# Five expert pieces split during the first three batches, and the entries looked up before the last down products

### What is the reference?

```python
x = x + tanh(g_xattn) * attention(layernorm(x), ctx, Wq, Wkv, Wout)   # 16 heads, 64 keys, causal
u = layernorm(x)
scores = softmax(u @ gate_w.T)                      # 8 experts
weights, idx = top_k(scores, 2)
y = sum over the 2 chosen e of weight_e * ((silu(u @ w1[e].T) * (u @ w3[e].T)) @ w2[e].T)
z = (silu(u @ ws1.T) * (u @ ws3.T)) @ ws2.T         # shared expert
x = x + tanh(g_ffn) * (y + z)
```

### What was edited?

Pieces 2 to 6 (the image) are loaded as float32 into `rows` during the first three iterations, split there by ScalarE and GpSimd, stored as float16 halves in DRAM, and loaded from there into their place in the last iteration. Pieces 0 and 1 are split in the last iteration, and pieces 7 to 15 go through six slots, of which two lie over xn2 and x2T; all loads are issued before SyncE counts the first add. In the last feed-forward the scalings of the one-hots follow each one-hot singly, the tiles' entries are found ahead of down products 1 to 3, and down 3 runs after the first rows have been turned. Smaller parts: the weights of the pairs are copied by ScalarE, the mask of the softmax has its own function ahead of the subtraction, and the factor 1/S_P of the softmax sums moved into the cast of the turned probabilities.

```diff
--- before.py
+++ after.py
@@ -79,6 +79,7 @@
...
+        image = nc.dram_tensor("image", (5 * P, HALF), F16)
...
@@ -250,20 +253,42 @@
         def x_tile(t):
             return x_sb[:, bass.ds(t * D, D)]
 
+        IMAGE = (2, 3, 4, 5, 6)
+        DIRECT = (0, 1)
+        STAGE = {0: 0, 1: 1, 7: 2, 8: 3, 9: 0, 10: 1, 11: 4, 12: 5, 13: 2, 14: 3, 15: 0}
+
...
+            if slot_ < 4:
+                return x_sb[:, slot_ * (HALF // 2):(slot_ + 1) * (HALF // 2)]
+            if slot_ == 4:
+                return xn2[:, 0:HALF // 2]
+            return x2T[:, :, :, :].rearrange("p h c t -> p (h c t)").bitcast(F32)[:, 0:HALF // 2]
+
+        def image_raw(n):
+            return rows[:, (n % 2) * (HALF // 2):(n % 2 + 1) * (HALF // 2)]
+
+        image_out = GT[:, :, :, :, :].rearrange("p s h c t -> p (s h c t)")
+        image_hi, image_lo = image_out[:, 0:HALF // 2], image_out[:, HALF // 2:HALF]
 
         def w_piece(k):
...
@@ -304,13 +329,12 @@
 
         PIECES = 2 * E
         PARTS = 4
-        LO_BY_POOL = (0, 1, 2, 4)
         HI_AT_TURN = {1: (20, 21), 2: (22, 23), 3: (24, 25), 4: (27, 28), 5: (30, 31)}
         HI_AT_END = {3: (26,), 4: (29,)}
         LO_FIRST = 7
...
@@ -369,42 +393,79 @@
                     sp.dma_start(xrows[bass.ds((4 * b + i) * P, P), :],
                                  xn2[:, i * D:(i + 1) * D]).then_inc(st_rows, 16)
 
+            def raw_of(k):
+                return experts[k // 2][:, (k % 2) * (HALF // 2):(k % 2 + 1) * (HALF // 2)]
+
+            def load_image_raw(n):
+                sp.dma_start(image_raw(n), raw_of(IMAGE[n])).then_inc(ld_raw[n % 2], 16)
+
+            def store_image(n):
+                sp.wait_ge(img_lo, PARTS * (n + 1))
+                sp.dma_start(image[n * P:(n + 1) * P, :], image_out[:, 0:HALF]).then_inc(st_img, 16)
+
+            def load_image(n):
+                sp.wait_ge(st_img, 16 * (n + 1))
+                whi, wlo = w_home(IMAGE[n])
+                for h, part_ in enumerate((whi, wlo)):
+                    sp.dma_start(part_, image[n * P:(n + 1) * P, h * (HALF // 2):(h + 1) * (HALF // 2)]).then_inc(ld_img, 16)
+
+            def load_piece(k):
+                if w_round(k) > 1:
+                    sp.wait_ge(w_split[w_slot(k)], PARTS * (w_round(k) - 1))
+                sp.dma_start(w_raw(k), raw_of(k)).then_inc(ld_w[w_slot(k)], 16)
+
+            sp.wait_ge(st_init, 32)
+            load_image_raw(0)
+            sp.wait_ge(shared_lo, 2)
+            load_image_raw(1)
+            store_image(0)
+            load_image_raw(2)
             store_rows(0)
-            for b in range(1, B - 1):
-                store_base(b - 1)
-                store_rows(b)
-
-
-            def load_pieces(lo, hi):
-                for k in range(lo, hi):
-                    s = w_slot(k)
-                    if w_round(k) > 1:
-                        sp.wait_ge(w_split[s], PARTS * (w_round(k) - 1))
-                    sp.dma_start(w_piece(k)[0], experts[k // 2][:, (k % 2) * (HALF // 2):(k % 2 + 1) * (HALF // 2)]
-                                 ).then_inc(ld_w[s], 16)
-
-            sp.wait_ge(st_base, 16 * PER * (B - 2))
-            load_pieces(0, 2)
-            store_base(B - 2, 0, 1)
-            load_pieces(2, 4)
-            store_base(B - 2, 1, PER)
-            sp.wait_ge(st_base, 16 * PER * (B - 1))
-            load_pieces(4, 10)
+            store_image(1)
+            load_image_raw(3)
+            store_base(0)
+            store_image(2)
+            load_image_raw(4)
+            store_rows(1)
+            store_image(3)
+            store_base(1)
+            sp.wait_ge(st_base, 16 * PER * 2)
+            load_piece(0)
+            load_piece(1)
+            sp.wait_ge(q_mm, NG * B)
+            load_image(0)
+            load_image(1)
+            store_image(4)
+            store_rows(2)
+            sp.wait_ge(s_mm, 2 * NT)
+            load_image(2)
+            load_image(3)
+            sp.wait_ge(turned, turn_no(B - 1, "p", 2)[0])
+            load_image(4)
+            store_base(2)
+            sp.wait_ge(st_base, 16 * PER * 3)
+            load_piece(7)
+            load_piece(8)
+            load_piece(9)
+            load_piece(10)
             store_rows(B - 1)
-            sp.wait_ge(st_init, 32)
+            sp.wait_ge(st_rows, 16 * NT)
+            sp.wait_ge(turned, turn_no(B, "x2", PER - 1)[0])
+            load_piece(11)
             sp.wait_ge(st_pairs, 16 * 2 * PER * (B - 1))
             sp.dma_start(listed[:, :, :].rearrange("p r c -> p (r c)"),
                          lists[:, :].rearrange("(p f) c -> p (f c)", p=P)).then_inc(ld_listed, 16)
+            sp.wait_ge(h_mm, NT)
+            load_piece(12)
             store_base(B - 1)
-            load_pieces(10, 14)
+            for k in range(13, PIECES):
+                load_piece(k)
             sp.sem_inc(landed, 1)
 
 
             for j in range(TILES):
                 sp.wait_ge(added[j % RING], 16 * (j // RING + 1))
                 sp.sem_inc(landed, 1)
-                if j < 2:
-                    load_pieces(14 + j, 15 + j)
 
 
         @block.gpsimd
...
@@ -501,24 +564,35 @@
                     nc.gpsimd.tensor_tensor(wlo[:, cols], raw[:, cols], whi[:, cols],
                                             ALU.subtract).then_inc(w_split[w_slot(k)], 1)
 
+            def image_rest(n):
+
+                pool.wait_ge(img_hi, n + 1)
+                size = HALF // 2 // PARTS
+                for q in range(PARTS):
+                    cols = slice(q * size, (q + 1) * size)
+                    nc.gpsimd.tensor_tensor(image_lo[:, cols], image_raw(n)[:, cols], image_hi[:, cols],
+                                            ALU.subtract).then_inc(img_lo, 1)
+
             def iteration(b, prev, nxt):
 
                 softmax_sub(b, 3)
+                if not nxt:
+                    split_piece(0)
+                elif prev is not None:
+                    image_rest(2 * b - 1)
                 for i in range(PER):
                     if not nxt and i == 3:
-                        split_piece(0)
+                        split_piece(1)
                     softmax_mul(b, i)
...
-                    split_piece(1)
-                    split_piece(2)
                 if prev is None:
                     power1(2)
                 elif nxt:
                     scatter_pairs(prev)
                 else:
                     scatter_pairs(prev, (0,))
-                    split_piece(4)
                 if nxt:
+                    softmax_mask(b + 1)
+                    image_rest(2 * b)
                     softmax_sub(b + 1, 0)
                 power2(b, 0)
...
@@ -654,11 +729,34 @@
             def split_piece(k):
                 raw, whi, _ = w_piece(k)
                 act.wait_ge(ld_w[w_slot(k)], 16 * w_round(k))
-                if k in LO_BY_POOL:
-                    hi(whi, raw, S_W)
-                    hi(raw, raw, S_W).then_inc(w_hi, 2)
+                hi(whi, raw, S_W).then_inc(w_hi, 2)
+
+            def direct_hi(k):
+                raw, whi, _ = w_piece(k)
+                act.wait_ge(ld_w[w_slot(k)], 16 * w_round(k))
+                hi(whi, raw, S_W)
+
+            def direct_scale(k):
+                raw = w_raw(k)
+                hi(raw, raw, S_W).then_inc(w_hi, 2)
+
+            def image_high(n):
+                act.wait_ge(ld_raw[n % 2], 16 * (n // 2 + 1))
+                if n == 0:
+                    act.wait_ge(shared_lo, 2)
                 else:
-                    hi(whi, raw, S_W).then_inc(w_hi, 2)
+                    act.wait_ge(st_img, 16 * n)
+                hi(image_hi, image_raw(n), S_W)
+
+            def image_scale(n):
+                hi(image_raw(n), image_raw(n), S_W).then_inc(img_hi, 1)
+
+            def copy_weights(b):
+
+                act.wait_ge(route_step, 13 * b + 10)
+                if b > 0:
+                    act.wait_ge(st_pairs, 16 * 2 * PER * b)
+                hi(pair[:, :, :, 1].bitcast(F32), m[:, 3:5, :].rearrange("p k i -> p i k")).then_inc(pair_w, 1)
 
             def split_half(n):
                 raw, whi, _ = w_piece(n // 2)
@@ -668,12 +766,12 @@
 
             def send_lists():
 
-                act.wait_ge(row_hot, 2 * PER)
                 act.wait_ge(sent_step, 3)
-                for v in range(2):
-                    for g in range(2 * PER):
+                for g in range(2 * PER):
+                    act.wait_ge(row_hot, g + 1)
+                    for v in range(2):
                         nc.scalar.activation(send[:, 1 + v, g, :], in_row[:, g, :], ACT.Copy,
-                                             scale=sent[:, v, g:g + 1]).then_inc(hots, 1)
+                                             scale=sent[:, v, g:g + 1]).then_inc(sends, 1)
                 act.wait_ge(ld_listed, 16)
                 hi(got0[:, 1, :], listed[:, :, 1].bitcast(F32), S_SEND).then_inc(got0_hi, 1)
...
                 scores_out(c, 3)
                 turn_hi(c, "x2", 1)
```

(112 more changed lines are left out.)

16 lines of the change are left out of this document (6 added, 10 removed).

### What does the profiler show before the change?

How to read it: one execution, slowest core, us unless ns; L and a number is a source line. 1 busy time by engine, 2 the same in 40 slices (tenths; PEclk the granted TensorE clock), 3 DMA queues, 4 the chain that set the end, 5 groups by cost and what they waited for, 6 DMA issues and landing times.

```text
span 506.3 us, 7626 instructions
## 1 busy us (share of the span) xinstructions
PE 433.3 (86%) x2445; PEld 233.2 (46%) x2446; DVE 321.8 (64%) x684; ACT 244.9 (48%) x444; POOL 221.9 (44%) x193
## 2 busy tenths in 40 slices
PE   2599789998999989997778669959999999999981
PEld 1355445554555545554334235424554555555540
DVE  4778868889489885897887667862434434434430
ACT  3869565663445634475712535643433433433430
POOL 4107435404554055457480040734555455465432
PEclk9999999999999999998988799999999999999996
DMA  8800001120011200143857065965666665665553
GB/s 320 374 3 1 1 0 43 43 84 2 1 43 41 85 2 1 43 166 93 310 125 150 0 210 159 244 163 99 107 114 115 111 115 104 123 103 107 102 63 41
DMA packets 18318, 50.75 MB, mean 100 GB/s; under 512 B 3249, under 2 KB 3505, under 8 KB 17650
## 3 DMA queue, kind: packets, MB, share of 16 engines
q0 software_dynamic: 9504, 20.48, 22.5%
q1 hardware_dynamic: 8786, 29.91, 17.6%
HBM read 31.61 MB, written 18.77 MB: 99 GB/s over the span
## 4 chain that ended last, share of the span: by engine, by line
PE 59%; DVE 18%; ACT 6%; issue 6%; POOL 5%; DMA 4%; POOLq 0%; SPq 0%; DVEq 0%; ACTq 0%
PE bank L1450 50%; PE bank L1455 8%; ACT arena L581 4%; DVE arena L876 2%; DVE xn L946 2%; DVE arena L877 2%; DVE mv L892 2%; DVE mx L984 2%; POOL arena L492 2%; DVE x_sb L924 1%; DMA x_sb<-in_x 1%; DMA out<-rows,entry 1%; DMA x_sb<-in_experts 1%; POOL arena L501 1%; POOL lists L471 1%
## 5 line engine op out<-in xcount | busy, mean ns | idle before, releaser
L1450 PE MATMUL bank<-arena 128*128 128x512 f16 (+1 forms) x576 | 110.3, 348 | 3.2 <-issue 1.5
L1450 PE MATMUL bank<-arena,GT 128*128 x468 | 108.9, 383 | 2.2 <-issue 2.2
L565 POOL DMA_INDIRECT out<-rows,entry x39 | 61.7, 1581 | 87.0 <-ACT rows L853 34.9
L1450 PE MATMUL bank<-arena,gT 128*128 (+1 forms) x330 | 81.1, 382 | 3.2 <-DVE gT L876 2.8
L1450 PEld LDWEIGHTS bank<-arena 128*128 128x128 f16 x576 | 56.1, 99 | 52.0 <-issue 4.9
L581 ACT ACTIVATE arena<-bank 128x512 f16<-128x512 f32 (+1 forms) x88 | 49.5, 586 | 50.3 <-PE bank L1450 30.2
L1450 PEld LDWEIGHTS bank<-arena,GT 128*128 128x128 f16 x468 | 46.2, 99 | 50.2 <-issue 4.8
L541 POOL DMA_INDIRECT rows<-xrows,entry x39 | 40.2, 1031 | 42.4 <-DVE entry L1255 25.1
L876 DVE TENSOR_TENSOR GT<-bank,GT 128x512 f16<-128x512 f32 x39 | 26.9, 690 | 46.2 <-ACT GT L581 46.1
L492 POOL TENSOR_TENSOR arena<-arena,rd 128x1024 f32<-128x1024 f32 x16 | 30.5, 1906 | 51.3 <-DVE rd L989 51.3
L1409 DVE SCALAR_TENSOR_TENSOR uu<-th,bank 128x256 f32<-128x256 f32 x39 | 16.4, 421 | 55.5 <-ACT th L832 55.2
(11 more groups left out here) (163 smaller groups left out, 604.0 us busy)
## 6 DMA issues: line engine op xcount, KB each, us to landing
x_sb<-in_experts SPq DMA_DIRECT2D x16, 768.0 KB, 5.1
xrows<-xn SPq DMA_DIRECT2D x16, 256.0 KB, 2.2
out<-x_sb SPq DMA_DIRECT2D x16, 256.0 KB, 2.0
x_sb<-in_x SPq DMA_DIRECT2D x2, 1024.0 KB, 9.5
x_sb<-in_x SPq DMA_DIRECT2D x1, 2048.0 KB, 17.4
arena<-in_wq SPq DMA_DIRECT2D x1, 1024.0 KB, 9.4
arena<-in_wout SPq DMA_DIRECT2D x1, 1024.0 KB, 13.4
rows<-in_experts SPq DMA_DIRECT2D x1, 768.0 KB, 17.9
```

Source lines behind the costliest of these rows:

```text
L565: nc.gpsimd.indirect_dma_start(out=out, out_offset=bass.IndirectOffsetOnAxis(ap=entry[:, 1, j:j + 1], axis=0), in_=Y[:, j % RING, :], in_o ...
L1450: last = nc.tensor.matmul(dst, a, b, start=n == 0, stop=n == len(steps) - 1)
```

### How long did it take before?

| | |
|---|---|
| median of 3 runs | 506.93 us (505.86 to 511.84) |
| the profiled execution | 508.09 us, span 506.3 us |
| PE busy | 433.3 us, 86% |
| VectorE (DVE) busy | 321.8 us, 64% |
| ScalarE (ACT) busy | 244.9 us, 48% |
| GpSimd (POOL) busy | 221.9 us, 44% |
| DMA | 50.75 MB, mean 100 GB/s |

### What was expected?

TensorE was taken as the limit over most of the span, but waiting on GpSimd, ScalarE and VectorE chains where the change acts. Savings of 4 + 5 + 6 less 3 lost give 12 us: 495.0 us, range 487 to 503.

### Did it help?

The kernel now needs 4.0% less time.

The changed kernel takes 489.48 us (median of 4 runs, 486.35 to 490.64) beside 509.38 us for the kernel before on the same chip: ratio 0.960, 95% interval 0.955 to 0.965. The profiled execution took 488.76 us and has a span of 487.0 us. PE is busy for 427.6 us (88%), DVE for 307.9, ACT for 249.9, POOL for 230.0. The DMA engines moved 58.61 MB in place of 50.75.

A forecast was written before the change was run, and what follows sets the result against it.

The forecast's parts named there:

- The splits at the end of the last iteration, 4 us: End of last iteration: GpSimd's 3.52 us split of piece 4 and ScalarE's 1.37 us passes move earlier, saving 4 us.
- Scalings and down products, 5 us: Last feed-forward: scalings run one hot behind VectorE, three down products fill PE's idle time during the gathers, saving 5 us.
- Piece 15 ahead of the adds, 6 us: First expert tiles, 330 to 345 us: loading piece 15 before the adds closes PE's gap, saving 6 us.
- Five splits in full iterations cost 3 us: Where PE is nearly full: ten added ScalarE passes delay evictions, 0.3 us lost each, 3 us in all; GpSimd has room.

### Why was the prediction right in its time and not in all of its steps?

It said 495.0 us with a range of 487 to 503, faster by 12 us as 4 + 5 + 6 - 3. Measured were 489.48 us beside 509.38, 19.9 us, and 19.3 us between the profiled spans. The 7.3 us between 12 and 19.3 are 2.0 in the last iteration, 2.2 in the last feed-forward and 3.8 in the first three iterations, less 0.7 in the expert part.

The main cause: the change shortens three stretches in which TensorE waited. The last iteration, from one batch's second reciprocal root to the next's, is 6.0 us shorter (52.91 to 46.89), the last feed-forward up to the first expert tile 7.2 us (38.25 to 31.04), and the expert part 5.3 us (201.49 to 196.19). The first three iterations hold the other 0.8 us.

- **"The splits at the end of the last iteration, 4 us": the direction is right, a second cause was missed.** Passes of the old sizes put back there, on all three engines, made that stretch 3.9 us longer (50.83 against 46.90), as forecast. The other part is one VectorE operation on 16 numbers a partition, the multiplication of the softmax sums, that the change folds into another factor. Put back alone, it made the stretch 2.6 us longer. The prediction did not speak of it. The two together were not run; singly they sum to 6.5 us, where 6.0 went.
- **"Scalings and down products, 5 us": under-sized at 7.2, and put together wrongly.** In an execution of the changed kernel with a run-time bounds check added, the gain is 8.4 us; its granted clock was 1.00 where that of the first was 0.50, in the feed-forward ahead of the last pairs. The prediction took the shorter wait for ScalarE's scalings and PE's 4.4 idle us next to the gathers, which three down products were to fill, as separate items. But the three stood behind the lookup of the entries before the change too; only the last of them moved, behind the first expert rows. What moved ahead is a hidden product and a turn, which now run while ScalarE scales. From VectorE's first operation on the last pairs' positions to the first gate operation, 8.3 us went (28.65 to 20.33): 6.5 ahead of the lookup (14.67 to 8.14) and 1.8 behind it. With the old order of the products put back alone 4.3 came back, with the scalings behind all one-hots alone 1.3, with both 7.2: each edit hides a part of the other's wait. The clock is part of it. With both undone PE is idle for 4 us behind the last one-hot and runs at a granted clock of 0.50, the lower of its two levels (1.2 GHz), for the next 4 us. The Trainium skill, "TensorE: Matmul & The Clock Gate", section "What's actually happening", says that "the default state is throttled, and activity releases the throttle"; the trace agrees, with 0.50 behind 0.04 us of work in 4 us, and 1.00 in the changed kernel, where PE has work. The last 1.1 us came back in no run. They lie behind the lookup (13.98 us before, 12.87 with both undone), where PE waited 2.77 us for the first expert rows before and 1.59 us with both undone. VectorE's split of piece 6, 1.75 us, stood right ahead of these rows and is gone; that it is the cause was not tried.
- **"Piece 15 ahead of the adds, 6 us": the size is near (5.3), the reason is half of it.** In the kernel before, ScalarE, which takes its work in order, held the next tile's tanh behind splits that waited 2.45 and 4.01 us for pieces 14 and 15. Their loads were issued at 323.02 and 328.76 us, 0.1 us after an add had landed, and 3.0 and 6.0 us after VectorE had emptied their slots. So their place behind the adds held them back, as the prediction says. What it left out is the number of slots. With six slots and the two loads put back behind the first two adds, the expert part was 195.51 us, against 195.71 without that. With the old four slots as well, which also leave pieces 10 to 12 to be loaded in that time, it was 202.90, and the three steps between tiles in question took 23.2 us against 16.5 (22.7 before the change). The first add waits for the issue of piece 13's load, and this one for a slot. So with these two loads behind the adds, the first add is issued 12.9 us after the first gate operation with four slots and 7.5 with six, and with six the loads come early enough. Four slots with all loads ahead of the adds were not run; whether the order alone would have closed the gap of the kernel before stays open.
- **"Five splits in full iterations cost 3 us": this step failed.** With the passes cut to 8 of 1536 columns on ScalarE and to four parts of 2 columns on GpSimd, the stretch from batch 0's root to batch 2's, which holds those of four of the five pieces, took 131.06 us, with all of them 131.08: they cost 0.02 us. The stretch ahead of it, with the fifth, took 80.26 us so, and 80.3 to 84.2 us in the kernels with all passes, 81.42 before the change: no cost can be told there from that spread. ScalarE and GpSimd did them in time in which they waited. Moreover the stretch between the roots became 1.1 us shorter than before (132.23), since the same multiplication of the softmax sums, put back alone, costs 2.0 us in it. With the multiplication back the stretch is 0.8 us longer than before the change. Its trace shows where most of that can come from: the first multiplication of each of the two iterations took 0.52 and 0.51 us and ended with a part of GpSimd's new split, and 0.17 and 0.18 us before. So the splits are nearly free in a kernel without the multiplication; with it, the two would have cost each other time. The changed kernel with the multiplication and with the splits emptied was not run, so this share is read from the trace alone.

Why so small an operation counts: VectorE's multiplication of 16 numbers took 0.90 us beside GpSimd's pass over the previous tile and 0.17 us alone, and everything in VectorE's queue moved behind it. The kernel before has the chain of waits on VectorE there, the changed one on PE. The Trainium skill, "SBUF — State Buffer", section "Who interferes with whom", says that VectorE in its two-port modes, which `tensor_scalar` on SBUF can enter, and GpSimd share a port pair, and that the one that issues first has it for its whole instruction while the other is blocked. The trace agrees: GpSimd's pass began 1.0 us ahead of the multiplication, the 0.90 us end with that pass, and a variance step of 0.17 us took 2.48 us in the kernel before and ended 0.03 us after GpSimd's split of piece 4. In which mode VectorE ran no trace shows. So GpSimd's split also held the root's input back, and not only the root.

### What carries over to other kernels?

Work that is added to a full stretch is priced by the waits of the engine that takes it, not by its own length: 0.02 us here for eight ScalarE passes of 1.48 us and four GpSimd splits of 3.5 us. That price holds for the kernel in which it was measured; a small VectorE operation beside the same splits changes it. A late transfer on the chain of waits can be late by its place in the order, by too few buffers, or by both: here the order put back alone cost nothing, the order and the four slots together 7.2 us. So change one at a time, and both. And in a stretch with GpSimd busy, look for VectorE's smallest `tensor_scalar` operations with a duration far over their usual one: one kind of them put back cost 4.6 us over three iterations, where passes of 1.4 to 3.5 us put back cost 3.9.

### What did the runs show of the hardware that was not expected?

The same code lost a varying time early on. From the start to batch 0's root it took between 80.3 and 84.2 us. In the windows of two executions with equal code there, PE is busy for 1.92 of the first 4 us, and the granted clock behind is 0.64 in the first (the changed kernel) and 1.00 in the second (the one with both edits of the last feed-forward undone):

```profile
62.00:66.00 4.00, 1.92 (x10) 0.78 (x9) 3.57 (x12) 3.90 (x9) 1.48 (x1) 0.94 0.02 4
66.00:70.00 4.00, 4.00 (x13) 1.51 (x12) 3.25 (x6) 2.02 (x4) 1.60 (x1) 0.64 0.32 58
```

```profile
62.00:66.00 4.00, 1.92 (x11) 0.98 (x11) 3.33 (x12) 3.90 (x9) 1.24 (x1) 1.00 0.00 0
66.00:70.00 4.00, 4.00 (x22) 1.88 (x20) 4.00 (x7) 2.79 (x6) 1.84 (x1) 1.00 0.24 34
```

The first root comes 1.5 us later in the first (81.78 against 80.32 us). So in these executions the clock fell or held behind nearly the same work, and kernels of this length are better compared stretch by stretch than by a few medians.
